# Routed expert tiles 37 to 39 in a section of their own, stepped over when the counted tiles are at most 36

**Trace summary.** The page is one execution under the profiler, slowest core; times in us unless marked ns, Lnnn a source line. Parts: engine busy times, 40 slices in busy tenths (PEclk is TensorE's granted clock), DMA queues, the critical chain, the costliest instruction groups (busy, mean ns, idle before and its releaser), DMA issues.

```text
span 463.9 us, 8691 instructions
## 1 busy us (share of the span) xinstructions
PE 400.3 (86%) x2617; PEld 347.9 (75%) x2617; DVE 340.2 (73%) x582; ACT 281.9 (61%) x415; POOL 242.6 (52%) x438
## 2 busy tenths in 40 slices
PE   5997987989999999999999999999999982004887
PEld 4674865769999999999999999877767751002677
DVE  4278648857889677776777676644977999979885
ACT  3365668855455454545454544667647799999472
POOL 1267644766878565666656500644529123474541
PEclk9998999999999999999999999999999998555999
DMA  8669970058676867776777731720000000000022
GB/s 271 249 213 346 348 257 0 1 187 289 229 275 222 295 223 267 241 268 238 259 253 245 268 114 35 251 112 1 1 0 0 1 0 0 1 0 1 1 76 106
DMA packets 31652, 71.29 MB, mean 154 GB/s; under 512 B 3571, under 2 KB 19702, under 8 KB 26614
## 3 DMA queue, kind: packets, MB, share of 16 engines
q1 hardware_dynamic: 28982, 66.33, 41.1%
q0 software_dynamic: 1152, 4.19, 2.5%
q10 hardware_dynamic: 1472, 0.20, 0.3%
HBM read 55.12 MB, written 15.60 MB: 152 GB/s over the span
## 4 chain that ended last, share of the span: by engine, by line
PE 64%; ACT 11%; DVE 9%; POOL 7%; issue 4%; DMA 2%; SPq 1%; POOLq 1%; DVEq 0%; ACTq 0%
PE ps L183 47%; PE ps L761 11%; DVE S L201 5%; PE ps L764 4%; ACT UA L189 3%; POOL G L195 2%; PE ps L180 2%; ACT ps L189 2%; DMA stg<-n_L_cond_skill_gate_dram 1%; POOL Hl L192 1%; ACT tS L189 1%; ACT xnT L189 1%; DVE G L192 1%; DMA wscr<-wst 1%; POOL XCh L195 1%
## 5 line engine op out<-in xcount | busy, mean ns | idle before, releaser
L716 POOL CAST xg<-XT 128x64 fp32r x312 | 113.3, 410 | 57.2 <-PE ps L183 51.8
L189 ACT ACTIVATE Gb<-ps 128x512 f32<-128x512 f32 x110 | 65.6, 597 | 96.3 <-PE ps L183 96.1
L183 PE MATMUL ps<-xg,Wr 128*128 128x256 f32 x936 | 120.2, 284 | 1.4 <-issue 1.3
L192 DVE TENSOR_TENSOR HbS<-Gb,ps 128x512 f32<-128x512 f32 x110 | 75.4, 686 | 59.8 <-PE ps L183 56.6
L183 PEld LDWEIGHTS ps<-xg,Wr 128*128 128x128 f32 x936 | 114.2, 190 | 1.9 <-POOL xg L716 1.7
L189 ACT ACTIVATE Hh<-HbS 128x512 fp32r<-128x512 f32 x110 | 69.1, 628 | 12.9 <-DVE HbS L192 12.7
L761 PE MATMUL ps<-WD,Hh 128*128 x312 | 74.3, 328 | 0.0
L764 PE MATMUL ps<-WD,Hl 128*128 x312 | 69.4, 223 | 0.0
L192 DVE TENSOR_TENSOR Hl<-HbS,Hh 128x512 fp32r<-128x512 f32 x92 | 66.7, 736 | 2.2
L764 PEld LDWEIGHTS ps<-WD,Hl 128*128 128x128 f32 x312 | 59.8, 192 | 0.0
L761 PEld LDWEIGHTS ps<-WD,Hh 128*128 128x128 f32 x312 | 59.0, 189 | 0.0
(11 more groups left out here) (187 smaller groups left out, 691.6 us busy)
## 6 DMA issues: line engine op xcount, KB each, us to landing
Wr<-wscr SPq DMA_DIRECT2D x39, 1024.0 KB, 5.0
wscr<-wst SPq DMA_DIRECT2D x16, 512.0 KB, 5.2
yscr<-Yb SPq DMA_DIRECT2D x39, 128.0 KB, 2.7
stg<-n_L_cond_skill_gate_dram SPq DMA_DIRECT2D x8, 256.0 KB, 5.9
stg<-in_L_cond_skill_up_dram SPq DMA_DIRECT2D x8, 256.0 KB, 6.1
wdr<-n_L_cond_skill_down_dram SPq DMA_DIRECT2D x8, 256.0 KB, 6.1
out_dram<-X SPq DMA_DIRECT2D x7, 256.0 KB, 2.0
X<-in_x_dram SPq DMA_DIRECT2D x3, 512.0 KB, 6.5
```

Of the source, the lines that this page charges most:

```text
L183: return lambda e: e.matmul(o_, l, r, start=start, stop=stop, skip_group_check=True)
L189: return lambda e: e.activation(o_, i_, func, **kw)
L192: return lambda e: e.tensor_tensor(o_, a, b, op)
L716: k_xg[i] = pool.do(lambda e, s=s: e.tensor_copy(xg[:, i % XR, :, T * s:T * s + T], XT[:, :, :, bass.ds(regb[i][s], 1)].rearrange("p a t o ...
```

**Old kernel.**

| what | value |
|---|---|
| median of three runs | 461.05 us (460.5 to 463.55) |
| the profiled execution | 465.63 us |
| its span in the trace | 463.9 us |
| TensorE busy | 400.3 us, 86% of the span |
| VectorE, ScalarE, GpSimd busy | 340.2, 281.9, 242.6 us |
| mean granted clock | 0.952 |

**Reference program.**

```python
def _gemma_mlp(x, gate_w, up_w, down_w):
    g = jnp.einsum('bsh,hi->bsi', x, gate_w)
    u = jnp.einsum('bsh,hi->bsi', x, up_w)
    return jnp.einsum('bsi,ih->bsh', jax.nn.gelu(g, approximate=True) * u, down_w)
rw = jax.nn.softmax(router_logits)              # 128 sequences, 8 experts
w, sel = jax.lax.top_k(rw, 2)                   # two experts of each
w = w / w.sum(axis=-1, keepdims=True)
dense_w = zeros((128, 8)).at[arange(128)[:, None], sel].add(w)
for g, u, d, we in experts:                     # x: (128, 32, 128), hidden 512
    acc = acc + we[:, None, None] * _gemma_mlp(x, g, u, d)
out = acc + _gemma_mlp(x, shared_gate, shared_up, shared_down)
...
x = x + _L1_ffn_ref(out, w_gate, w_up, w_down)
```

**Modification.** The tile loop ends at tile 35. The number of filled tiles goes into a 40th entry of the table of experts (times 512), and every engine loads it into a register before the loop. Tiles 36 to 38 are emitted by five queues of their own, with semaphores of their own, inside an `If` that each engine takes when the register is over 36 x 512. Inside it the tiles run one behind the other, with no fetch or load ahead and one pair of buffers (`pair`). A DMA before the loop fills the last 24 rows of `yscr`, so that they hold finite values if the section is stepped over. The shared pieces that stood behind tile 38 now stand behind tile 35, ahead of the `If`.

```diff
+NM = 36
...
+    def over(self, load, limit, inner, *waits):
+
+        box = {}
+        self.items.append((waits, lambda e: box.update(v=load(e)), None, 0))
+        return lambda: self.items.append((box, limit, inner, None))
+
+    def emit(self, eng, seen=()):
+        seen = dict(seen)
         for waits, fn, sem, by in self.items:
+            if by is None:
+                with eng.If(waits["v"] > fn):
+                    sem.emit(eng, seen)
+                continue
...
+            dve.do(cp(etF[0:1, NT:NT + 1], S[0:1, 95:96]), d_cum)
...
-            dve.do(ts(etI[:, 0, 0:NT], etF[:, 0:NT], 512.0, None, MUL), d5)
+            dve.do(ts(etI[:, 0, 0:NT + 1], etF[:, 0:NT + 1], 512.0, None, MUL), d5)
...
-            a = act.do(acp(Hh[:, place(n), :], HbS[:, place(n), :]), d_hb[n], *opt(p_dn, n - 4), *free)
+            a = act.do(acp(Hh[:, n % 4, :], HbS[:, place(n), :]), d_hb[n], *opt(p_dn, n - 4), *free)
...
+        l_fill = sp.dma(lambda e: e.dma_start(yscr[SL * NM:SL * NT, :], XT[0:SL * (NT - NM), 0, :, :].bitcast(F32).rearrange("p t b -> p (t b)")),
+                        sem("s_fill"), 1, *d_xt)
...
+        def pair(i):
+            return i % 2 if i < NM else 1
...
+        inner = [Queue(sem(n)) for n in ("s_pe2", "s_act2", "s_dve2", "s_pool2", "s_sp2")]
+        outer = (pe, act, dve, pool, sp)
+
+        def tiles(e):
+            return e.value_load(etI[0:1, 0, NT:NT + 1], min_val=0, max_val=NT * 512)
+
+        branch = [q.over(tiles, NM * 512, r, d_et) for q, r in zip(outer, inner)]
-        for i in range(NT + 1):
+        for i in range(NM + 1):
...
-        sum_y(NT - 1, p_down[NT - 1])
+        sum_y(NM - 1, p_down[NM - 1])
+        kept = [list(a_) for a_ in (fG, fU, fY, fH, fYb, y_tok)]
+        for b_ in branch:
+            b_()
+        pe, act, dve, pool, sp = inner
+        sp.wait(l_fill)
+        for i in range(NM, NT):
+            fetch(i)
+            load_tile(i)
+            expert_of(i)
+            for u in range(2):
...
+                unit(i, u)
+            split_h(i)
+            p_down[i] = down(i)
+            sum_y(i, p_down[i])
+        ended = [(q.sem, q.n) for q in inner[:4]] + [y_tok[i % 4] for i in range(NM, NT)]
+        for q in inner:
+            q.wait(*ended)
+        pe, act, dve, pool, sp = outer
+        for a_, k_ in zip((fG, fU, fY, fH, fYb, y_tok), kept):
+            a_[:] = k_
...
-        pool.wait(*y_tok, d_sidx, *moe_done)
+        pool.wait(*y_tok, l_fill, d_sidx, *moe_done)
```

More of the change, by code:

```diff
@@ L45, in wait @@
         self.items.append((waits, None, None, 0))
-    def emit(self, eng):
-        seen = {}
+    def over(self, load, limit, inner, *waits):
[4 more added lines that the diff above has]
+        seen = dict(seen)
         for waits, fn, sem, by in self.items:
+            if by is None:
+                with eng.If(waits["v"] > fn):
+                    sem.emit(eng, seen)
+                continue
             for s, v in waits:
@@ L349, in route @@
                 yield
+            d_cum = d_
             d_ = dve.do(tt(S[:, 96:104], S[:, 88:96], S[:, 80:88], SUB), d_)
+            dve.do(cp(etF[0:1, NT:NT + 1], S[0:1, 95:96]), d_cum)
             d5 = dve.do(ts(etF[:, 0:NT], iof[0:1, 0:NT], S[0:1, 88:89], None, ALU.is_ge))
@@ L608, in shared_split @@
         def shared_split(n, eng, *free):
-            a = act.do(acp(Hh[:, place(n), :], HbS[:, place(n), :]), d_hb[n], *opt(p_dn, n - 4), *free)
-            h_lo[n] = eng.do(tt(Hl[:, place(n), :], HbS[:, place(n), :], Hh[:, place(n), :].bitcast(F32), SUB), a)
+            a = act.do(acp(Hh[:, n % 4, :], HbS[:, place(n), :]), d_hb[n], *opt(p_dn, n - 4), *free)
+            h_lo[n] = eng.do(tt(Hl[:, n % 4, :], HbS[:, place(n), :], Hh[:, n % 4, :].bitcast(F32), SUB), a)
         def flat(A, j, a=0, b=4):
@@ L619, in shared_down @@
             B, ws = BY[k], slice(128 * q, 128 * q + 128)
-            hi, lo = Hh[:, place(m), :], Hl[:, place(m), :]
+            hi, lo = Hh[:, m % 4, :], Hl[:, m % 4, :]
             pe.do(mm(B, SD[:, 0, ws], hi, q == 0, False), h_lo[m], *fY[k], sig=False)
@@ L646, in load_tile @@
                 Wr[:, i % 3, :, :, :].bitcast(F32).rearrange("p m a h -> p (m a h)"), wscr[bass.ds(regw[i], 128), :]),
-                s_wr[i % 3], i // 3 + 1, *(w_out.values() if i == 2 else ()), *((k_wd,) if i == 0 else ()), *opt(p_unit, i - 3))
+                *((s_wr[i % 3], i // 3 + 1) if i < NM else (s_wz[i - NM], 1)), *(w_out.values() if i == 2 else ()), *((k_wd,) if i == 0 else ()), *opt(p_unit, i - 3))
         expert_of(0)
@@ L739, in unit @@
             p_unit[i] = p_
+        def pair(i):
+            return i % 2 if i < NM else 1
         def split_h(i):
-            b = i % 2
+            b = pair(i)
             for u in range(2):
@@ L748, in program @@
         s_y = [sem(f"s_y{k}") for k in range(4)]
+        s_z = [sem(f"s_z{k}") for k in range(NT - NM)]
+        s_wz = [sem(f"s_wz{k}") for k in range(NT - NM)]
         y_tok = [None] * 4
@@ L754, in down @@
         def down(i):
-            b, r = i % 2, i % 4
+            b, r = pair(i), i % 4
             for h in range(2):
@@ L775, in sum_y @@
             y_tok[r] = sp.dma(lambda e, i=i, r=r: e.dma_start(
-                yscr[SL * i:SL * i + SL, :].rearrange("(r s) (t h) -> (s t) r h", r=2, t=T), Yb[:, r, :, :]), s_y[r], i // 4 + 1, d_)
+                yscr[SL * i:SL * i + SL, :].rearrange("(r s) (t h) -> (s t) r h", r=2, t=T), Yb[:, r, :, :]), *((s_y[r], i // 4 + 1) if i < NM else (s_z[i - NM], 1)), d_)
             fYb[r] = (y_tok[r],)
@@ L782, in program @@
             fetch(i)
-        for i in range(NT + 1):
+        inner = [Queue(sem(n)) for n in ("s_pe2", "s_act2", "s_dve2", "s_pool2", "s_sp2")]
[4 more added lines that the diff above has]
+        for i in range(NM + 1):
             if i >= 2:
                 sum_y(i - 2, p_down[i - 2])
-            if i < NT:
+            if i < NM:
                 if i:
@@ L791, in program @@
                 split_h(i)
-                if i + 3 < NT:
+                if i + 3 < NM:
                     load_tile(i + 3)
-                if i + XR < NT:
+                if i + XR < NM:
                     fetch(i + XR)
@@ L797, in program @@
                 for n in range(HK, HK + 2):
-                    shared_up(n, d_h[NT - 1, n % 2])
+                    shared_up(n, d_h[NM - 1, n % 2])
                     shared_hidden(n)
-                shared_split(HK, dve, p_down[NT - 2])
+                shared_split(HK, dve, p_down[NM - 2])
             if i >= 4:
@@ L804, in program @@
                 p_down[i - 1] = down(i - 1)
-        sum_y(NT - 1, p_down[NT - 1])
+        sum_y(NM - 1, p_down[NM - 1])
[9 more added lines that the diff above has]
+            for u in range(2):
+                if i == NM:
+                    dve.wait(h_lo[HK], *(d_hb[HK + v] for v in range(2)))
+                    act.wait(h_lo[HK], *(d_hb[HK + v] for v in range(2)))
+                unit(i, u)
[8 more added lines that the diff above has]
+            a_[:] = k_
         moe_done = ((pe.sem, pe.n), (dve.sem, dve.n), (act.sem, act.n))
         l_g = {}
-        pool.wait(*y_tok, d_sidx, *moe_done)
+        pool.wait(*y_tok, l_fill, d_sidx, *moe_done)
         for p in (2, 3, 0, 1):
@@ L863, in program @@
             if HK + 1 < n <= 32:
-                shared_split(n - 1, dve if n < 17 or n > 30 else pool, *(moe_done if n - 1 >= HK + 2 else (p_down[NT - 2],)))
+                shared_split(n - 1, dve if n < 17 or n > 30 else pool, *(moe_done if n - 1 >= HK + 2 else (p_down[NM - 2],)))
             if n >= HK + 2:
```

**After the run.** Faster: a run takes 2.7% less time than it did.

The changed kernel took 450.12 us (median of four runs, 447.53 to 452.28) where the kernel before took 461.28 us beside it: 11.2 us less, ratio 0.9726 with a 95% interval of 0.9673 to 0.9778. The kernel before is not steady to better than some microseconds. Medians and ranges are over all runs and ratios over fast runs alone, so a ratio is not the quotient of the two medians beside it. By the ratios the first comparison gained 12.6 us (10.2 to 15.1) and the second 15.6 (12.8 to 18.5): the two gains agree within their intervals, and the 3 us between their medians need no cause of their own.

What follows compares the result with a forecast made beforehand. The prediction took TensorE to bound the routed tiles. It summed 461.05 - 14.2 (three tiles) + 2.7 (jump) + 0.7 (other additions) = 450.3 us, with a range of 446.5 to 455.0.

Steps and rivals of the forecast that it cites:

- Three tiles come off the path, 14.2 us: Routed tiles on TensorE: removing three tiles of 4.72 us saves 14.2 us, and nothing else would hold the end.
- The routing fills at most 36 tiles, nine chances in ten: Expert routing: 256 pairs fill 32 tiles, rounding adds 3.5 on average; chance of 37 or more one in ten.
- The jump costs 2.7 us: Branch behind the tile loop: engines jump side by side, charged once as one small DMA landing, 2.7 us.
- The fill, the register loads and the counter cost 0.7 us: Additions: five register loads, a 393 KB fill beside the first tiles and two tiny VectorE operations, together 0.7 us.
- the 461.05 us that the prediction started from: Whole kernel before the change: the time taken as the base of the sum, 461.05 us.
- The way to the slower side, some 12 us for each tile of the section and 486 us: Section behind the loop: 37 or more tiles filled, three run serially at some 12 us each; slower by over 1%: 0.11.

Runs made afterwards that it cites:

- the first comparison: The changed kernel against the kernel before, four runs: median 450.12 us beside 461.28 us, ratio 0.9726 (0.9673 to 0.9778).
- the second: The same changed kernel measured again beside later runs of the kernel before: median 449.64 us beside 463.70 us, ratio 0.9663 (0.9601 to 0.9724).

**Why the prediction was right.**

The prediction was 450.3 us, in a range of 446.5 to 455.0, and the kernel took 450.12. The main cause is the removed work: in the routed tiles TensorE is the engine that everything waits for, one tile costs it 4.72 us, and the traces give 174.64 us before and 160.48 us after for the stretch from tile 2 to the shared expert, 14.16 us less. With the three tiles taken out of the loop and no branch, no section and no register loads added (the fill stays, under a busy TensorE), the kernel took 450.13 us where the kernel before took 463.70.

**Three tiles come off the path, 14.2 us.** Right, to the hundredth of a microsecond in the trace, and nothing else became the limit: TensorE is busy for all 5.00 us of the stretch from 271 to 276 us, where the tiles end.

**The routing fills at most 36 tiles, nine chances in ten.** Right, and by no margin: the reference's inputs fill exactly 36. One more and all three tiles of the section run.

**The jump costs 2.7 us.** Wrong: this term was mis-sized, and what it measured is nothing on the path. The prediction took the landing of a small DMA as a stand-in, since no row priced a jump. The branch took 45 to 72 ns on four engines and 375 ns on TensorE's sequencer, which met it 2.2 us ahead of the array; the last matmul before it and the first behind it follow each other without idle time. With the branches left out the kernel took 449.05 us, and its stage from the shared expert to the gathered results lasted 24.33 us against 24.34 with them. With all additions and no removal, the 39 tiles computed in the loop, it took 464.61 us beside 463.53 of the kernel before, ratio 1.0009 (0.9965 to 1.0053); with the jump's 2.7 us and the 0.7 us of the other additions it would be 1.007. The Trainium skill's page "Advanced Engine Details and Errata" puts a compare-and-branch at about 108 ns in its section "Control Flow Timing"; four engines stayed under it and TensorE's sequencer was above it. The Trainium skill's page "Runtime: NRT & Kernel Launch" says, in "Instruction fetch mechanics", that a taken branch to code outside the window of fetched instructions waits for a DMA fetch. The 375 ns of TensorE may hold something of that kind, which no run here separates (its record is 80 ns where the section is entered and not jumped over); a wait that reached the array does not show.

**The fill, the register loads and the counter cost 0.7 us.** Near: from tile 0 to tile 2 the five traces of kernels that issue the fill beside the first weight loads take 0.6 us more in the mean (7.89 to 8.87 us) than the three of the others (7.62 to 7.91), because tile 1 waits for its weights. That the fill makes this load longer is likely and not shown. The register loads cost nothing there: 7.64 us with them and 7.62 without, the fill late in both.

**Why the total still came out.** With 14.2 off and 0.6 on, the gain should be 13.6 us; the first comparison showed 11.2 and the second 14.1. The kernel before had a median of 461.28 us in four runs of the first and of 463.53 and 463.70 us in later ones, so the 461.05 us that the prediction started from was 2.5 us low, and the 2.7 us charged for a jump that costs nothing stood in for it. That two errors of this size cancel is luck. 463.6 - 14.2 + 0.6 = 450.0 us is the sum as it should have been; with the right jump and the low start it would have been 447.5, still inside the range. The time was right, one of its terms was not.

**The way to the slower side, some 12 us for each tile of the section and 486 us.** It didn't happen, but its price was too low. With the limit of the branch set to 0, so that the section runs, the kernel took 506.05 us (one execution). The prediction added 5.0 us for the weight load, 4.7 for TensorE at full clock and about 2 for passing and the write; the tiles were 17.0 and 16.6 us apart. In the 17.0 TensorE idled for 7.3 and 1.5 us, 1.7 more than the 7 allowed, and worked for 8.3 us and not 4.7, since the granted clock was 0.50 for most of this work: the gate and up matmuls took 4.7 us where they take 3.1 at full clock, the down matmuls 3.6 where they take 1.6.

**What to carry to other kernels.**

Padding computed for the worst case costs its full share where the stage is bound by one engine that never idles: price one unit of it from the distance of neighbouring units, and multiply. A branch over the rare part costs nothing here: the sequencer of TensorE, the engine that bounds the time, meets it 2.2 us ahead of the array, its condition was loaded long before, and on the other engines it is 45 to 72 ns. Look in the trace how far ahead the sequencer of the bounding engine runs before charging for a jump. But price the rare part as it is written too, with its waits and the granted clock behind them: here it costs 56 us against a gain of 14, and the inputs stand exactly at the limit.

**What the runs showed of the hardware.**

- TensorE's sequencer took a compare-and-branch 2.2 us ahead of the array, and its record is longer than those of other engines: 375 ns (468 in the kernel with all 39 tiles in the loop) against 45 on GpSimd, 50 on ScalarE, 58 on SyncE and 72 on VectorE. Where the section is run and not jumped over, TensorE's record at its start is 80 ns.
- Where nothing in the code differs, the time up to the tiles did: tile 0 started at 97.4, 98.6, 99.4 and 100.1 us in traces of kernels whose code ahead of it is the same (without the jump, section run, and the changed kernel twice). From tile 2 to the shared expert all six traces of kernels with 36 tiles in the loop have 160.48 us, and both with 39 have 174.64. The scatter of the total, 458.83 to 467.23 us for the kernel before, is in part made ahead of the tiles, and a term of 1 us is better read from one stage of a trace than from medians.
